# Banded attention: the copy of the turned probabilities between two pairs of exponentials

**Profile.** How to read it: one execution, slowest core, us unless ns; L and a number is a source line. 1 busy time by engine, 2 the same in 40 slices (tenths; PEclk the granted TensorE clock), 3 DMA queues, 4 the chain that set the end, 5 groups by cost and what they waited for, 6 DMA issues and landing times. The chain is left out here.

```text
span 2430.9 us, 44702 instructions
## 1 busy us (share of the span) xinstructions
PE 2026.0 (83%) x12912; PEld 1200.7 (49%) x12913; DVE 1524.4 (63%) x3338; ACT 1312.6 (54%) x3127; POOL 578.8 (24%) x624
## 2 busy tenths in 40 slices
PE   4599989998999979999324899999999999995991
PEld 4367666666666766666222333343343334332770
DVE  5577767776777762222353987877777787760331
ACT  1255545555555555555201376777677677774440
POOL 0334334343343411111465003000300210000115
PEclk6799999999999999999656699999999999998996
DMA  8000001000000011111210000000000000001112
GB/s 267 27 17 17 17 18 31 18 16 18 16 30 19 17 37 40 39 39 39 71 43 8 1 1 10 1 2 2 10 1 2 1 10 1 1 1 72 42 45 75
DMA packets 53803, 67.99 MB, mean 28 GB/s; under 512 B 9313, under 2 KB 42977, under 8 KB 52962
## 3 DMA queue, kind: packets, MB, share of 16 engines
q1 hardware_dynamic: 43618, 45.03, 5.8%
q0 software_dynamic: 9984, 20.47, 2.8%
HBM read 41.35 MB, written 24.12 MB: 27 GB/s over the span
## 5 line engine op out<-in xcount | busy, mean ns | idle before, releaser
L1252 DVE TENSOR_REDUCE a_halfmax<-ps 128x2 f32<-128x1024 f32 x512 | 601.4, 1219 | 133.9 <-PE ps L1139 132.1
L1362 ACT ACTIVATE a_probT<-ps 128x512 f32<-128x512 f32 x1024 | 544.4, 602 | 248.2 <-PE ps L1192 247.3
L1192 PE MATMUL ps<-a_qm,a_padded 64*128 64x512 f32 x1024 | 362.5, 445 | 28.6 <-ACT a_padded L1315 18.0
L1192 PEld LDWEIGHTS ps<-a_qm,a_padded 64*128 64x128 f32 x1024 | 160.1, 186 | 328.8 <-ACT a_probT L1362 276.0
L1139 PE MATMUL ps<-a_padded,a_qs 64*128 64x512 f32 x1024 | 284.3, 475 | 44.4 <-DVE a_halfmax L1252 24.5
L357 PE MATMUL ps<-a_xnb,a_w_qk 128*128 128x512 f32 x512 | 255.8, 625 | 36.0 <-DMA a_w_qk<-in_qkv 19.8
L1202 PE MATMUL ps<-a_probT,a_vaug 128*32 128x512 f32 x2048 | 275.0, 609 | 0.7 <-ACT a_probT L1362 0.7
L535 ACT ACTIVATE a_prob<-a_masked,a_negmax 128x256 f32<-128x256 f32 (+1 forms) x512 | 247.1, 485 | 14.6 <-DVE a_negmax L467 14.6
L316 POOL TENSOR_TENSOR a_qk<-a_rope 128x512 f32<-128x512 f32 x128 | 163.3, 1288 | 359.5 <-DVE a_rope L450 358.6
L805 POOL DMA_DIRECT2D rows_out<-e_y x120 | 64.7, 539 | 654.1 <-DVE e_y L890 314.9
L544 ACT COPY a_probT<-ps 128x512 f32<-128x512 f32 x112 | 65.6, 586 | 253.3 <-PE ps L390 253.3
(11 more groups left out here) (186 smaller groups left out, 3316.3 us busy)
## 6 DMA issues: line engine op xcount, KB each, us to landing
a_w_qk<-in_qkv SPq DMA_DIRECT2D x16, 512.0 KB, 3.6
e_xt<-rows_in SPq DMA_DIRECT2D x120, 64.0 KB, 1.8
rows_out<-e_y POOLq DMA_DIRECT2D x120, 64.0 KB, 1.8
rows_in<-n_zeros SPq DMA_DIRECT2D x1, 4864.0 KB, 29.2
up<-in_up SPq DMA_DIRECT2D x2, 2048.0 KB, 14.5
down<-in_down SPq DMA_DIRECT2D x2, 2048.0 KB, 7.3
rows_in<-n_zeros SPq DMA_DIRECT2D x1, 2816.0 KB, 38.6
x<-in_x SPq DMA_DIRECT2D x8, 256.0 KB, 5.3
```

The lines of the kernel that those rows point to most:

```text
L1192: nc.tensor.matmul(line_bank(n), padded[rows, k % G, HEADS[i] % 2, kt * P:(kt + 1) * P], qm[rows, k % 2, qc * CH:(qc + 1) * CH], start=Tru ...
L1252: nc.vector.tensor_reduce(halfmax[:, k % 2, t, pair::2, c], banks, AX.X, ALU.max, negate=True).then_inc(dve_free, 1)
L1362: nc.scalar.activation(probT[:, u % NPB, :], line_bank(n), ACT.Exp, scale=HD1 ** -0.5).then_inc(line_free, 1)
```

**Starting point.**

| | before |
|---|---|
| time, median of 3 runs | 2430.23 us (2429.1 to 2432.05) |
| the profiled execution: time, span | 2432.61 us, 2430.9 us |
| its mean granted TensorE clock | 0.921 |
| busy in the span: TensorE matmuls | 2026.0 us, 83% |
| VectorE | 1524.4 us, 63% |
| ScalarE | 1312.6 us, 54% |
| GpSimd | 578.8 us, 24% |
| from 240 to 720 us, all within the banded attention: TensorE matmuls | 440.9 of 480 us |
| VectorE, ScalarE, GpSimd there | 358.7, 262.6, 184.7 us |

**Reference program.**

```python
q, k, v = rope(proj(Wq, bq)), rope(proj(Wk, bk)), proj(Wv, bv)     # 16 heads of 64
...
scores = einsum('bhnqd,bhnkd->bhnqk', qb, kcat) * scale            # 128 queries x 256 keys
scores = where(valid, scores, -1e30)                               # the band
attn = softmax(scores, axis=-1)
ctx = einsum('bhnqk,bhnkd->bhnqd', attn, vcat)
...
return merged @ Wo.T + bo
```

**Change tried.** ScalarE's program in one step was: scale of block s - 3, turned probabilities of block s - 1, high parts of queries or keys, four exponentials of block s, values. It becomes: scale, exponentials of heads 0 and 1, turned probabilities, high parts, exponentials of heads 2 and 3, values. The two waits that stood in front of the four exponentials now stand in front of the first pair. No instruction is added or taken away, and the other engines' programs are as they were.

```diff
--- before.py
+++ after.py
@@ -527,10 +527,11 @@
                     nc.scalar.copy(v[:, at:at + 4, :].rearrange("p t d -> p (t d)"),
                                    pair_of(("v", u), last).rearrange("p a n -> p (a n)")).then_inc(v_ready, 1)
 
-                def exponentiate(m):
-                    act.wait_ge(prob_turned, ONE + (b * NB + max(m - 1, 0)) * 2)
-                    act.wait_ge(recip_done, ONE + b * NB + max(m - 3, 0))
-                    for h in range(GH):
+                def exponentiate(m, pair):
+                    if pair == 0:
+                        act.wait_ge(prob_turned, ONE + (b * NB + max(m - 1, 0)) * 2)
+                        act.wait_ge(recip_done, ONE + b * NB + max(m - 3, 0))
+                    for h in (2 * pair, 2 * pair + 1):
                         act.wait_ge(masked_ready, ONE + (b * NB + m) * GH + h + 1)
                         nc.scalar.activation(prob[:, m % 2, h, keys(m)], masked[:, m % 2, h, keys(m)], ACT.Exp,
                                              bias=negmax[:, m % 2, h:h + 1], scale=-1.0,
@@ -552,14 +553,17 @@
                     nc.scalar.copy(scale[:, m % 2, :, :].rearrange("p a q -> p (a q)"), ps[:, 6, 256:512]).then_inc(scale_ready, 1)
 
                 for s in stages:
-                    for stage, m in ((keep_scale, s - 3), (keep_turned, s - 1)):
-                        if is_block(m, last):
-                            stage(m)
+                    if is_block(s - 3, last):
+                        keep_scale(s - 3)
+                    if is_block(s, last):
+                        exponentiate(s, 0)
+                    if is_block(s - 1, last):
+                        keep_turned(s - 1)
                     for what, u in units_at(s - 1, last):
                         if what == "qk":
                             keep_high(u)
                     if is_block(s, last):
-                        exponentiate(s)
+                        exponentiate(s, 1)
                     for what, u in units_at(s, last):
                         if what == "v":
                             keep_values(u)
```

**Outcome.** Run time went down by 0.67%.

The changed kernel takes 2413.95 us (median of 4 runs, 2413.62 to 2416.12) against 2431.03 us for the kernel before (median of 4, 2429.1 to 2432.05): ratio 0.9933, 95% interval 0.9915 to 0.995, that is 17.1 us or 0.7% less. The profiled execution spans 2411.9 us against 2430.9 us, with a mean granted clock of 0.923 against 0.921.

A forecast was written before the change was run, and what follows sets the result against it. TensorE was taken to set the pace from 80 to 1000 us, losing time in small waits. The sum was 2430.2 - 15 (exponentials) - 4 (values' copy) + 1 (small shifts) = 2412 us, 8 times in 10 between 2405 and 2425.

The forecast's parts named there:

- The wait in front of the transposes: TensorE's 16 waits for ScalarE's exponentials, one per group of four heads: 0.90 us each goes, 14 to 15 us in all.
- The wait for the reciprocals that follows: TensorE's next wait, for the spread reciprocals, after the one for the exponentials: moves along with it and stays, no gain.
- The wait for the values' copy: TensorE's 13.6 us of waits before the projection: ScalarE starts about 0.3 us sooner, 13 times, 4 us less.
- Later casts of the keys' high parts: Casts up to 1 us later in some stages; VectorE had about that much idle time there, so nothing counted.
- The copy between the pairs: Strongest opposing case: ScalarE's copy lengthens the exponentials-scale-mask loop, 0.58 us in each of 16 groups, 9 us, 2439 us; slower: 0.05.
- The "1 us for small shifts": Allowance in the sum for the whole kernel: 1 us added to the time for small shifts.

**Why the prediction held, and where its terms were off.**

**The main cause.** TensorE was busy nearly throughout the banded attention and waited once per group of four heads, 16 times in all, about 0.9 us each, for the last of four exponentials in front of the transposes of the probabilities. ScalarE had stood idle for 3.2 us ahead of its part of that work, because its copy of the previous block's probabilities stood first in its queue and waited for TensorE; in the last 1.7 us of it a tile of masked scores of this block was there already. With two exponentials (0.98 us) ahead of the copy that idle time is used, the wait fell from 15.0 to 1.2 us in all, and the kernel took 2414.0 us against 2431.0. In further runs, with 2428.6 us for the kernel before, the parts were taken alone. With the pair moved in that one step of eight alone the kernel took 2410.2 us; with the pair moved in the seven others alone 2428.8 us. With one exponential moved instead of two, 0.41 us of the 0.90 us wait was left and the time was 2420.5 us. A smaller part of the gain is the clock of TensorE, which fell less often once this wait was gone (below).

The Trainium skill, in "TensorE: Matmul & The Clock Gate", section "Architectural detail: the array is 16× 32×32, not 1× 128×128", says that ScalarE's queue is strictly first in, first out. The trace agrees: the first masked tile was out at 624.33 us, ScalarE was idle until its copy started at 626.02, and no exponential started ahead of the copy.

**The wait in front of the transposes, forecast as 14 to 15 us less.** Right: 13.8 us less.

**The wait for the reciprocals that follows would move along and stay.** Right: 17.3 and 17.6 us. It stayed because the values' copy and the scale behind the exponentials moved up with them. Where the exponentials were made sooner by putting the casts of the keys' high parts behind them, with nothing moved into idle time, this wait grew to 33.9 us and the kernel took 2440.0 us against 2428.6.

**The wait for the values' copy, forecast as 0.3 us less in each of 13 cases, 4 us.** This term was put at twice its size: the wait fell by 0.16 us each, from 13.6 to 11.5 us. I had set the copy's old start against the mask of an unchanged step. In the changed kernel that mask comes about 0.1 us later after the start of the block's scores (3.14 to 3.23 us instead of 3.06). In the step before it (read in one group) ScalarE starts later: its first instruction is now an exponential that waits for the mask, 1.50 us ahead of those scores, where the copy had started 1.57 us ahead of them; its scale and VectorE's mask, which follow, are late by the same.

**Later casts of the keys' high parts would cost nothing.** Right: VectorE's wait for them rose from 2.2 to 10.6 us, but its wait for the scale fell from 96.9 to 78.2 us, and TensorE's waits behind it did not grow. With the pair moved in the seven other steps alone the first wait rose as much, to 10.2 us, and the kernel took the time of before.

**The copy between the pairs as a cost of 0.58 us a group.** It did not come: with the pair moved in the seven steps alone, where the gain in front of the transposes is absent, the time was the same (ratio 0.9999, interval 0.9988 to 1.001). What did come is the later mask of about 0.1 us above.

**The "1 us for small shifts".** This allowance, put at 1 us of loss, stood for what was not worked out. Two terms were missing in it, and they have opposite signs. At the start of each later sequence TensorE waits for GpSimd's copy of the activations, which stands behind four indirect DMAs and comes no sooner (in the last of the three it starts 12.8 us after the group's weight load in both kernels): TensorE arrives 0.9 us sooner and waits 0.9 us longer, three times, 2.8 us given back. The other is the clock. Of the 14 groups from the second to the fifteenth, six of the kernel before had a granted clock below 1.00 in part, and three of the kernel after; a group at 0.97 takes 1.5 us longer (50.54 against 49.01 us), so about 4.5 us were gained there. The sum by rows is 14 x 1.1 - 2.8 + 4.5 = 17 us for these groups, which took 709.0 us before and 692.8 after, 16.2 less. So the predicted 2412 us for a measured 2413.95 is partly luck: 2 us too much for the values' copy and the 2.8 us given back are made up by the clock. In the kernel before, the pair of waits (0.90 us for the exponentials, 1.03 us for the reciprocals) was followed by a clock of 0.57 or 0.58 over the next 4 us in five of 16 places; with both waits kept and the pair moved in the seven other steps alone, by 0.50 to 0.58 in four of 16. Where the first wait is gone in 15 of 16 places, in the kernel after and with the pair moved in the one step alone, no fall followed in any of the 32; with 0.41 us of it left, in one of 16; with both merged into one of 2.07 us, in 11 of 16. So the shorter wait and the rarer fall of the clock go together in six traces. They are of one execution each, so the 4.5 us is not a mean, and why the clock falls behind some of these waits and not behind others of the same length stays open.

**What to carry to other kernels.**

In an engine that works through its queue in order, look for a wait at the head of the queue with ready work behind it. The gain to expect is the smallest of three: the part of that idle time in which the work is ready, the work moved, and the wait of the bottleneck at its end (here 1.7, 0.98 and 0.90 us). It came only in the step where the bottleneck did wait. Check what the same engine does next for the bottleneck: if only one result gets sooner and not the rest of the queue, the wait moves on to the next one. Count also the waits for engines that don't speed up, since each of them gives a part back.

**What was not expected of the hardware.**

The granted clock of TensorE answered to where its idle time lay, not only to how much there was. In the kernel before, waits of 0.90 and 1.03 us with transposes between them left the clock at its full level in 11 of 16 places (a group then takes 49.0 us). In the other five it fell towards the lower of the two levels (1.2 and 2.4 GHz); one of them, with the waits ending at 216.15 and 218.27 us, in windows of 2 us:

```profile
216.00:218.00 2.00, 1.09 (x8) 0.85 (x8) 0.67 (x3) 1.74 (x5) 1.50 (x2) 1.00 0.11 33
218.00:220.00 2.00, 1.73 (x14) 1.43 (x16) 2.00 (x10) 1.50 (x7) 0.00 (x0) 0.57 0.10 33
220.00:222.00 2.00, 2.00 (x20) 1.62 (x17) 1.38 (x5) 0.95 (x4) 0.00 (x0) 0.58 0.00 0
```

One wait of 2.07 us in their place, in the kernel with the casts of the keys' high parts behind the exponentials, was followed by such a fall in 11 of 16 places: its windows from 584 to 588 us show 0.56 and 0.58, the 16 context matmuls took 1.97 us instead of 1.09, and the group 50.5 us. In the kernel after, a wait of 1.79 us for the activations was followed by the same, while one of 1.85 us at 266.22 us was not (the first: timeline, 655 to 706 us, and a window of 2 us):

```profile
668.25 3.29 PE L357 MATMUL ps<-a_xnb,a_w_qk 128*128 128x512 f32 x4 [1.79 <-POOL a_xnb L326]
```

```profile
670.00:672.00 2.00, 2.00 (x6) 1.00 (x5) 0.00 (x0) 0.00 (x0) 0.00 (x0) 0.50 0.03 8
```

The four projection matmuls took 3.29 us there and 1.98 us elsewhere. Where the clock fell, an idle time of about 2 us of TensorE so cost 1.3 to 1.5 us beyond itself.
